# Value products 512 columns wide, four heads of one key tile together, in every second unit of an attention stage

## The chip, the cores and the metric

The kernel runs on one core of one Trainium2 chip. The metric is the device time of one execution in microseconds (us). The unchanged kernel took 1817.53 us, the median of three runs that lie between 1816.84 and 1819.52 us. The execution that the profiler recorded took 1820.88 us by the same clock, and its trace spans 1819.1 us from the first to the last instruction.

The engines are named as the profile names them. PE is the matrix engine, PEld its weight loads, DVE the vector engine, ACT the activation engine, POOL the general engine, and SP the engine that issues the DMAs.

## What is computed

There are 16 sequences. Each gets multi-head attention with 16 heads of 16 channels over 512 positions and a masked softmax. A feed-forward part with ternary weights follows, and the input is added at the end. Cut to what matters here:

```python
# x: (16, 256, 512), mask: (16, 512), T = 512 positions, H = 16 heads, Dh = 16
Q, K, V = (proj(Wq), proj(Wk), proj(Wv))            # (B, H, T, Dh)
att = jnp.einsum('bhqd,bhkd->bhqk', Q, K) * (1.0 / math.sqrt(Dh)) + b[0]
att = att * m + (1.0 - m) * NEG_INF
att = jax.nn.softmax(att, axis=-1)
y = jnp.einsum('bhqk,bhkd->bhqd', att, V)            # the value products
# then: h = silu(y Wgate) * (y Wup), rms norm, projection back, x + result
```

The change is in the last line of the attention, the product of the softmax weights with V.

## The kernel before

There are two stages one behind the other, `attention` and `feed_forward`. Only the first is changed.

In `attention` the 16 batches pass one after another. Four heads are a group, four groups a batch, and a group is the work of one step. A step has eight **units**, so a batch has 32 units, numbered 0 to 31 here. Each unit of a regular batch gives PE the same four things:

- two **max products** (`mx_ps`, line 746). For one head and 128 queries, all 512 scores are computed without the shift of the softmax, into one of two PSUM banks, `mx_ps[0]` and `mx_ps[1]` in turn. DVE takes the maximum of each (line 563, `neg_max`). A max product waits until DVE has reduced the one before last, because that one used the same bank (`max_done`, line 745);
- a pair of **score products** (`sc_ps`, line 715) for two heads of one key tile of 128 keys, into one of two pairs of banks. ACT takes their exponentials into `probs` (line 464), 1024 columns in one instruction. These scores belong to the group two steps earlier, whose maxima are known by then;
- one **value step** (`av_ps`, line 759, in `values`). For the four heads of one key tile, `vx` (keys by 32 columns: 16 value channels, a column of ones for the sum, padding) is multiplied with 256 of the 512 columns of `probs`. The four heads stand at four column tiles of the array, 32 columns each, so four products run at a time. The data is fp32, and each product appears as two matmul records in the trace, so a value step has eight. Two value steps, the left and the right half of the columns, complete a key tile, and eight complete a group. Value steps run four units (`AV_LAG`) behind the scores.

The order within a unit is max product, two scores, max product, value step. In unit 3 of each step (units 3, 11, 19, 27) the value step stands ahead of the scores instead. It is the last of its group there, and ACT copies `av_ps` out (`copy_av`, line 466) before the exponentials of that unit.

At the end of some units PE has one more task, a **turn** (`turns_of`, line 180). For the next batch these are projections of Q and K (`qk`, units 3, 6, 10, 13) and of V (`v`, units 21, 27). For the batch before, the result is turned (`y`, units 20, 23, 25, 26). The maxima are turned at units 0, 8, 16, 24. A turn waits until the one before it has been copied out of `misc` by ACT or DVE. DVE has work of its own between the reductions: copying the K tiles (`copy_k`, line 552, in units 11 and 14), scales and limits of the feed-forward weights (lines 584, 588), their sums and comparisons, and dividing the result (`y_tile`).

Batch 0 and batch 15 are written out, and a loop takes batches 1 to 14 two at a time, so it goes back six times. After batch 15 two more steps have only scores and value steps.

Every order here is written by hand: the program of each engine is the sequence of the calls, and semaphores tie the engines together. The lines that matter most for the change are these:

```python
                    if j == AV_LAG - 1:
                        probs_times_v()          # unit 3 of a step: ahead of the scores
...
                    if j != AV_LAG - 1:
                        probs_times_v()          # other units: at the end
...
                wait(pe, max_done, GH * TT * s + i - 1)   # max product i: reduction i - 2 is done
```

Of the kernel before, what the change touches and what calls it, by code (L numbers as in the profile page):

```python
# [26 lines left out]
NB, C, T = 16, 256, 512  # L27
NH, DH = 16, 16
GH = 4
NG = NH // GH  # L30
CT, TT = C // P, T // P
UNITS = 2 * TT
AV_LAG = 4
# [33 lines left out]
def attention(nc, x, mask, wq, wk, wv, b, w_gate_up, w_proj, parts_d, bias_d, y_d, wgu_d, wp_d, gu_n, gu_in):  # L67
    with ExitStack() as ctx:
# [25 lines left out]
        vx = sb("vx", [P, 2, TT, NH, 2 * DH])  # L94
# [320 lines left out]
        def _(act):  # L415
# [42 lines left out]
            def exps(group, j):  # L458
                unit = UNITS * group + j
                k, half = j // 2, j % 2  # L460
                wait(act, scored, unit + 1)
                if half == 0:
                    wait(act, av_done, UNITS * (group - 1) + 2 * k + 2)
                act.activation(probs[:, k, 2 * half:2 * half + 2, :], sc_ps[j % 2][:, :, :], ACT.Exp).then_inc(exp_done, 1)  # L464

            def copy_av(group, g):
                wait(act, av_done, UNITS * group + UNITS)
                wait(act, y_turned, TT * (group - g) // NG if isinstance(group, int) else group - g)
                act.activation(av_s[:, g, :], av_ps[:, :], ACT.Copy).then_inc(av_copied, 1)

# [151 lines left out]
        def _(pe):  # L622
# [61 lines left out]
            def step(batch, half, par, st, turns, previous, exp, av, with_max, first=False):  # L684
# [7 lines left out]
                def probs_times_v():  # L692

                    a = j - AV_LAG
                    lag = 3 if a < 0 else 2
                    if av if a < 0 else exp:
                        values(s - lag, (st - lag) % NG, par if st >= lag else 1 - par, a % UNITS,
                               batch if st >= lag else batch - 1)

                for j in range(UNITS):  # L700
                    k, hh = j // 2, j % 2
                    if with_max:
                        max_bank(s, par, st, 2 * j)
                    if j == AV_LAG - 1:
                        probs_times_v()
                    if exp:
                        group, g = s - 2, (st + 2) % NG
                        gpar = par if st >= 2 else 1 - par
                        unit = UNITS * group + j
                        if j == 0:  # L710
                            wait(pe, max_in, 48 * group + 48)
                        wait(pe, exp_done, unit - 1)
                        for h in range(2):
                            head = GH * g + 2 * hh + h
                            last = pe.matmul(sc_ps[j % 2][:, h, :], qk[gpar][0:ROWS, 1, head, P * k:P * k + P],  # L715
                                             qk[gpar][0:ROWS, 0, head, :], start=True, stop=True)
                        last.then_inc(scored, 1)
                    if with_max:
                        max_bank(s, par, st, 2 * j + 1)
                    if j != AV_LAG - 1:  # L720
                        probs_times_v()
                    if UNITS * st + j not in turns:
                        continue
                    kind, i = turns[UNITS * st + j]
                    after(*previous)
                    if kind == "max":
                        turn_max(4 * batch + i, (st - 1) % 2)
                        previous = ("max", batch, i)
                    elif kind == "qk":
                        project_qk(batch + 1, i)  # L730
                        previous = ("qk", batch + 1, i)
                    elif kind == "v":
                        project_v(i)
                        previous = ("v", batch + 1, i)
                    elif kind == "y":
                        if i == 0:
                            wait(pe, av_copied, 4 * batch)
                        turn_y(i)
                        previous = ("y", batch - 1, i)
# [6 lines left out]
                pe.matmul(mx_ps[i % 2][:, :], qk[par][0:ROW_MAX, 0, GH * st + h, P * q:P * q + P],  # L746
                          qk[par][0:ROW_MAX, 1, GH * st + h, :], start=True, stop=True).then_inc(max_scored, 1)

            def values(group, g, par, a, batch):


                k, half = a // 2, a % 2
                wait(pe, exp_done, UNITS * group + 2 * k + 2)
                if a == 0:
                    wait(pe, av_copied, group)
                    wait(pe, v_copied, 4 * batch + 4)
                cols = slice(T // 2 * half, T // 2 * (half + 1))
                for h in range(GH):
                    last = pe.matmul(av_ps[32 * h:32 * h + 32, cols], vx[:, par, k, GH * g + h, :], probs[:, k, h, cols],  # L759
                                     start=(a == 0), stop=(k == TT - 1), tile_position=(0, 32 * h),  # L760
                                     skip_group_check=True)
                last.then_inc(av_done, 1)

# [9 lines left out]
            turn_max(4 * NB - 1, 1)  # L773
            for st in range(2):
                step(NB, NB // 2, 0, st, {}, None, True, True, False)
            for a in range(UNITS - AV_LAG, UNITS):
                values(4 * NB - 1, NG - 1, 1, a, NB - 1)
            wait(pe, max_copied, 4 * NB)
            wait(pe, av_copied, 4 * NB)
            for i in range(TT):  # L780
# [378 lines left out]
```

## Time and profile before

| | |
|---|---|
| median of three runs | 1817.53 us (1816.84 to 1819.52) |
| the profiled execution | 1820.88 us, span of its trace 1819.1 us |
| PE busy | 1733.7 us, 95% of the span |
| DVE busy | 1034.3 us, 57% |
| ACT busy | 988.7 us, 54% |
| POOL busy | 787.0 us, 43% |
| value products, line 759 | 4096 matmul records, 329.8 us of busy time |
| reductions of the max products, line 563 | 1024, 679.8 us |
| one regular batch of the attention | 61.45 us (from 937.74 to 999.19) |
| attention, from its first max product to its end | from 49 to 1075 us |

A matmul row gives the start and the length of a record. The length has the pipeline's depth in it and overlaps the next record, so the time that a matmul costs PE is the distance from its start to the start of the next one. For the same reason a wait of 0.1 to 0.3 us on PE hardly shows as idle time, and has to be read from the starts.

### The profile page before, as it was taken

Reading aid. Unit: us, or ns where it says so; the run is one execution under the profiler, and the core shown is the slowest. Engines: PE = TensorE matmul, PEld = TensorE weight load, DVE = VectorE, ACT = ScalarE, POOL = GpSimd, SP = SyncE. Lnnn points to the kernel's source line nnn. Section 1 sums busy time; section 2 is a strip of 40 time slices with the busy share of each in tenths; the row PEclk is TensorE's granted clock in tenths of the full one; section 3 lists DMA queues with packets and bytes.
Section 4 is the critical chain, followed back from the end, with each engine's and each line's share of the span. In section 5 each row is a group of like instructions: output and inputs, shape, how many; then the busy total and the mean of one; then the engine's idle time right before and its main releaser. Section 6 shows DMA issues by size and latency. Waiting matters only on the chain. (4 is left out here: it accounts for less than half of the span.)

```text
span 1819.1 us, 33645 instructions
## 1 busy us (share of the span) xinstructions
PE 1733.7 (95%) x10572; PEld 1002.7 (55%) x10572; DVE 1034.3 (57%) x1712; ACT 988.7 (54%) x1453; POOL 787.0 (43%) x850
## 2 busy tenths in 40 slices
PE   3799999999999999999999989999999999999997
PEld 2333434334333343344344337888888888888886
DVE  2778878778787788788788833232323232323232
ACT  2376777677677577667677764333333333333332
POOL 4455655555555466455456312333323232324221
PEclk9799999999999999999999999999999999999998
DMA  4344334334434423433342431001101010101010
GB/s 128 114 124 128 96 121 136 94 111 130 118 99 126 133 87 123 127 112 104 118 127 88 137 102 53 24 30 41 46 24 46 23 46 23 46 23 46 0 47 23
DMA packets 147452, 151.16 MB, mean 83 GB/s; under 512 B 22700, under 2 KB 126828, under 8 KB 147340
## 3 DMA queue, kind: packets, MB, share of 16 engines
q1 hardware_dynamic: 147340, 149.52, 26.4%
q8 instruction: 89, 1.46, 0.3%
q14 instruction: 23, 0.19, 0.0%
HBM read 100.17 MB, written 48.28 MB: 82 GB/s over the span
## 5 line engine op out<-in xcount | busy, mean ns | idle before, releaser
L563 DVE TENSOR_REDUCE neg_max<-mx_ps 128x1 f32<-128x512 f32 x1024 | 679.8, 689 | 198.8 <-PE mx_ps L746 193.6
L464 ACT ACTIVATE probs<-sc_ps 128x1024 f32<-128x1024 f32 x512 | 520.0, 1021 | 236.0 <-PE sc_ps L715 235.0
L955 POOL TENSOR_TENSOR ssq<-ssq,sq 128x512 f32<-128x512 f32 x120 | 168.0, 1400 | 451.6 <-ACT sq L1003 451.6
L759 PE MATMUL av_ps<-probs,vx 128*32 128x256 f32 x4096 | 329.8, 395 | 0.0
L1031 DVE TENSOR_TENSOR h<-up_ps,silu 128x512 f32<-128x512 f32 x128 | 88.5, 692 | 412.6 <-PE up_ps L1100 341.3
L746 PE MATMUL mx_ps<-gu_n 99*128 99x512 bf16 x512 | 197.3, 392 | 26.4 <-DMA gu_n<-parts_d 16.2
L746 PE MATMUL mx_ps<-qk_odd 99*128 99x512 bf16 x512 | 198.5, 393 | 21.7 <-issue 17.1
L1001 ACT ACTIVATE hh<-h 128x512 fp32r<-128x512 f32 x128 | 80.9, 632 | 254.2 <-DVE h L1031 254.2
L1100 PE MATMUL gate_ps<-yh,wgu 128*128 128x512 f32 x512 | 199.3, 389 | 1.2 <-POOL power L944 1.2
L1088 PE MATMUL out_ps<-wp,hh 128*128 128x512 f32 x512 | 200.1, 391 | 0.4 <-DVE hl L1035 0.4
L1088 PE MATMUL out_ps<-wp,hl 128*128 128x512 f32 x512 | 199.3, 389 | 0.0
L1100 PE MATMUL gate_ps<-yl,wgu 128*128 128x512 f32 x512 | 199.2, 389 | 0.0
L1100 PE MATMUL up_ps<-yh,wgu 128*128 128x512 f32 x512 | 199.2, 389 | 0.0
L1100 PE MATMUL up_ps<-yl,wgu 128*128 128x512 f32 x512 | 199.2, 389 | 0.0
L759 PEld LDWEIGHTS av_ps<-probs,vx 128*32 128x32 f32 x4096 | 81.6, 108 | 197.9 <-issue 168.0
L995 ACT ACTIVATE silu<-gate_ps 128x512 f32<-128x512 f32 x128 | 76.7, 599 | 194.8 <-PE gate_ps L1100 194.8
L352 POOL TENSOR_TENSOR rest<-qk_f,parts 128x512 f32<-128x512 f32 x64 | 74.3, 1160 | 205.1 <-ACT parts L437 204.9
L715 PE MATMUL sc_ps<-gu_n 102*128 102x512 bf16 x512 | 158.5, 391 | 0.0
L715 PE MATMUL sc_ps<-qk_odd 102*128 102x512 bf16 x512 | 152.8, 380 | 0.2
L1035 DVE TENSOR_TENSOR hl<-h,hh 128x512 fp32r<-128x512 f32 x128 | 88.7, 693 | 88.0 <-ACT hh L1001 88.0
L746 PEld LDWEIGHTS mx_ps<-gu_n 99*128 99x128 bf16 x512 | 49.3, 97 | 138.2 <-DVE neg_max L563 82.2
L746 PEld LDWEIGHTS mx_ps<-qk_odd 99*128 99x128 bf16 x512 | 50.0, 98 | 131.5 <-DVE neg_max L563 71.1
(102 smaller groups left out, 2385.7 us busy)
## 6 DMA issues: line engine op xcount, KB each, us to landing
parts_d<-parts SPq DMA_DIRECT2D x64, 384.0 KB, 2.5
gu_n<-parts_d SPq DMA_DIRECT2D x384, 64.0 KB
qk_odd<-parts_d SPq DMA_DIRECT2D x384, 64.0 KB
xs<-in_x_dram SPq DMA_DIRECT2D x16, 512.0 KB, 3.5
wf<-in_L_ffn_w_gate_up_dram SPq DMA_DIRECT2D x32, 256.0 KB, 3.0
y_d<-y_s SPq DMA_DIRECT2D x16, 512.0 KB, 3.3
yf<-y_d SPq DMA_DIRECT2D x16, 512.0 KB, 4.3
gu_n<-in_x_dram SPq DMA_DIRECT2D x8, 1024.0 KB, 7.4
```

The lines of the kernel that those rows point to most:

```text
L464: act.activation(probs[:, k, 2 * half:2 * half + 2, :], sc_ps[j % 2][:, :, :], ACT.Exp).then_inc(exp_done, 1)
L563: dve.tensor_reduce(out=neg_max[:, par, i:i + 1], in_=mx_ps[i % 2][:, :], axis=AX.X, op=ALU.max, negate=True).then_inc(max_done, 1)
L715: last = pe.matmul(sc_ps[j % 2][:, h, :], qk[gpar][0:ROWS, 1, head, P * k:P * k + P], qk[gpar][0:ROWS, 0, head, :], start=True, stop=True)
L746: pe.matmul(mx_ps[i % 2][:, :], qk[par][0:ROW_MAX, 0, GH * st + h, P * q:P * q + P], qk[par][0:ROW_MAX, 1, GH * st + h, :], start=True, st ...
L759: last = pe.matmul(av_ps[32 * h:32 * h + 32, cols], vx[:, par, k, GH * g + h, :], probs[:, k, h, cols], start=(a == 0), stop=(k == TT - 1) ...
L955: pool.tensor_tensor(ssq[:, par, :], ssq[:, par, :], sq[:, f % 2, :], ALU.add).then_inc(ssq_done, 1)
L995: act.activation(silu[:, f % 2, :], gate_ps[f % 2][:, :], ACT.Silu).then_inc(silu_done, 1)
L1001: act.activation(hh[:, f % 2, :], h[:, f % 2, :], ACT.Copy).then_inc(hh_done, 1)
L1031: dve.tensor_tensor(h[:, f % 2, :], up_ps[f % 2][:, :], silu[:, f % 2, :], ALU.mult).then_inc(h_done, 1)
L1035: dve.tensor_tensor(hl[:, f % 2, :], h[:, f % 2, :], hh[:, f % 2, :], ALU.subtract).then_inc(hl_done, 1)
L1088: last = pe.matmul(out_ps[i][:, :], part[:, f % 2, P * i:P * i + P], wp[:, f, :], start=(f == 0 and part is hh), stop=(f == FT - 1 and par ...
L1100: last = pe.matmul(bank[f % 2][:, :], wgu[:, k, col + P * f:col + P * f + P], part[:, par, k, :], start=(k == 0 and part is yh), stop=(k = ...
```

## The change

The value step takes all 512 columns of a key tile at once instead of 256, in every unit with an even number (0, 2, 4, 6 of a step), and always at the end of the unit. Units with an odd number have none. There are half as many value steps, so the counts on the semaphore `av_done` change from 8 to 4 per group, and what waits for it on ACT changes with them. After the last batch two value steps are left over instead of four.

```diff
@@ exps, copy_av (ACT)
                 if half == 0:
-                    wait(act, av_done, UNITS * (group - 1) + 2 * k + 2)
+                    wait(act, av_done, TT * (group - 1) + k + 1)
...
             def copy_av(group, g):
-                wait(act, av_done, UNITS * group + UNITS)
+                wait(act, av_done, TT * group + TT)
@@ step (PE)
                     a = j - AV_LAG
                     lag = 3 if a < 0 else 2
-                    if av if a < 0 else exp:
-                        values(s - lag, (st - lag) % NG, par if st >= lag else 1 - par, a % UNITS,
+                    if a % 2 == 0 and (av if a < 0 else exp):
+                        values(s - lag, (st - lag) % NG, par if st >= lag else 1 - par, a % UNITS // 2,
                                batch if st >= lag else batch - 1)
...
-                    if j == AV_LAG - 1:
-                        probs_times_v()
...
-                    if j != AV_LAG - 1:
-                        probs_times_v()
+                    probs_times_v()
@@ values (PE)
-            def values(group, g, par, a, batch):
+            def values(group, g, par, k, batch):
...
-                k, half = a // 2, a % 2
                 wait(pe, exp_done, UNITS * group + 2 * k + 2)
-                if a == 0:
+                if k == 0:
...
-                cols = slice(T // 2 * half, T // 2 * (half + 1))
                 for h in range(GH):
-                    last = pe.matmul(av_ps[32 * h:32 * h + 32, cols], vx[:, par, k, GH * g + h, :], probs[:, k, h, cols],
-                                     start=(a == 0), stop=(k == TT - 1), tile_position=(0, 32 * h),
+                    last = pe.matmul(av_ps[32 * h:32 * h + 32, :], vx[:, par, k, GH * g + h, :], probs[:, k, h, :],
+                                     start=(k == 0), stop=(k == TT - 1), tile_position=(0, 32 * h),
@@ after the last step (PE)
-            for a in range(UNITS - AV_LAG, UNITS):
-                values(4 * NB - 1, NG - 1, 1, a, NB - 1)
+            for k in range((UNITS - AV_LAG) // 2, TT):
+                values(4 * NB - 1, NG - 1, 1, k, NB - 1)
```

The order that follows on PE is shown at two places. In these rows `mx_ps0` and `mx_ps1` are the two banks of the max products, `sc_ps0` and `sc_ps1` those of the scores, and a number behind an x counts instructions in a row. The first place is the last batch, units 27, 28 and 29. Before:

```order
L746 MATMUL mx_ps0<-qk_odd 128x512
L759 MATMUL av_ps<-probs,vx 32x256 x4
L715 MATMUL sc_ps1<-qk_odd 128x512 x2
L746 MATMUL mx_ps1<-qk_odd 128x512
L746 MATMUL mx_ps0<-qk_odd 128x512
L715 MATMUL sc_ps0<-qk_odd 128x512 x2
L746 MATMUL mx_ps1<-qk_odd 128x512
L759 MATMUL av_ps<-probs,vx 32x256 x4
```

Now, from the first max product of unit 27 to the first of unit 29:

```order
L743 MATMUL mx_ps0<-qk_odd 128x512
L713 MATMUL sc_ps1<-qk_odd 128x512 x2
L743 MATMUL mx_ps1<-qk_odd 128x512
L743 MATMUL mx_ps0<-qk_odd 128x512
L713 MATMUL sc_ps0<-qk_odd 128x512 x2
L743 MATMUL mx_ps1<-qk_odd 128x512
L753 MATMUL av_ps<-probs,vx 32x512 x4
L743 MATMUL mx_ps0<-qk_odd 128x512
```

Two max products now stand next to each other wherever an odd unit ends without a turn, and before this was so only behind the unit with the early value step. The second place is in the loop, on PE, units 12 and 13, behind which a projection (`misc<-xh,w_h`) stands as a turn. Before:

```order
L715 MATMUL sc_ps0<-gu_n 128x512 x2
L62 REGISTER_ALU
L746 MATMUL mx_ps1<-qk_odd 128x512
L759 MATMUL av_ps<-probs,vx 32x256 x4
L62 REGISTER_ALU
L746 MATMUL mx_ps0<-qk_odd 128x512
L62 REGISTER_ALU
L715 MATMUL sc_ps1<-gu_n 128x512 x2
L62 REGISTER_ALU
L746 MATMUL mx_ps1<-qk_odd 128x512
L759 MATMUL av_ps<-probs,vx 32x256 x4
```

Now:

```order
L713 MATMUL sc_ps0<-gu_n 128x512 x2
L62 REGISTER_ALU
L743 MATMUL mx_ps1<-qk_odd 128x512
L753 MATMUL av_ps<-probs,vx 32x512 x4
L62 REGISTER_ALU
L743 MATMUL mx_ps0<-qk_odd 128x512
L62 REGISTER_ALU
L713 MATMUL sc_ps1<-gu_n 128x512 x2
L62 REGISTER_ALU
L743 MATMUL mx_ps1<-qk_odd 128x512
L62 REGISTER_ALU
L639 MATMUL misc<-xh,w_h 128x512
```

Here the projection follows the max product directly, where a value step stood between them. The order of the reductions and of the other work on DVE is unchanged.

## Rows read from the trace of the kernel before

**Rows 1.** The page: busy time, share of the span and instructions of each engine
```profile
PE 1733.7 (95%) x10572; PEld 1002.7 (55%) x10572; DVE 1034.3 (57%) x1712; ACT 988.7 (54%) x1453; POOL 787.0 (43%) x850
```
**Rows 2.** Busy time by stretch: the columns, and one regular batch
```profile
core 0: us, PE busy (x) PEld busy (x) DVE busy (x) ACT busy (x) POOL busy (x), PEclk, DMA share, GB/s
937.74:999.19 61.45, 61.10 (x457) 24.55 (x453) 50.37 (x87) 44.54 (x62) 35.35 (x42) 1.00 0.35 106
```
**Rows 3.** Timeline of PE, a plain unit: start, length, line, tiles, count
```profile
804.59 0.39 PE L746 MATMUL mx_ps<-qk_odd 99*128 99x512 bf16 x1
804.82 0.60 PE L715 MATMUL sc_ps<-qk_odd 102*128 102x512 bf16 x2
805.25 0.38 PE L746 MATMUL mx_ps<-qk_odd 99*128 99x512 bf16 x1
805.56 0.64 PE L759 MATMUL av_ps<-probs,vx 128*32 128x256 f32 x8
806.13 0.39 PE L746 MATMUL mx_ps<-qk_odd 99*128 99x512 bf16 x1
```
**Rows 4.** Timeline of DVE in the same stretch, with the idle time before it
```profile
805.02 1.34 DVE L563 TENSOR_REDUCE neg_max<-mx_ps 128x1 f32<-128x512 f32 x2 [0.20 <-PE mx_ps L746]
```
**Rows 5.** Timeline of PE in a regular batch: units 12, 15, and 19 with 20
```profile
832.59 0.59 PE L715 MATMUL sc_ps<-qk_odd 102*128 102x512 bf16 x2
833.32 0.39 PE L746 MATMUL mx_ps<-gu_n 99*128 99x512 bf16 x1
...
839.02 0.60 PE L715 MATMUL sc_ps<-qk_odd 102*128 102x512 bf16 x2
839.70 0.39 PE L746 MATMUL mx_ps<-gu_n 99*128 99x512 bf16 x1
...
846.65 0.60 PE L746 MATMUL mx_ps<-gu_n 99*128 99x512 bf16 x2
847.09 0.59 PE L715 MATMUL sc_ps<-gu_n 102*128 102x512 bf16 x2
847.82 0.39 PE L746 MATMUL mx_ps<-gu_n 99*128 99x512 bf16 x1
```
**Rows 6.** Timeline of DVE, units 19 and 20: three reductions, and the last of them alone
```profile
847.07 1.89 DVE L563 TENSOR_REDUCE neg_max<-mx_ps 128x1 f32<-128x512 f32 x3 [0.63 <-PE mx_ps L746]
...
848.28 0.68 DVE L563 TENSOR_REDUCE neg_max<-mx_ps 128x1 f32<-128x512 f32 x1
```
**Rows 7.** Timeline of PE behind the last batch: two value steps together
```profile
1066.28 1.07 PE L759 MATMUL av_ps<-probs,vx 128*32 128x256 f32 x16
1067.29 0.61 PE L715 MATMUL sc_ps<-qk_odd 102*128 102x512 bf16 x2
```
**Rows 8.** Timeline of PE: max products around a projection, and a turn of y
```profile
815.28 0.38 PE L746 MATMUL mx_ps<-gu_n 99*128 99x512 bf16 x1
...
816.91 0.39 PE L746 MATMUL mx_ps<-gu_n 99*128 99x512 bf16 x1
...
848.71 0.66 PE L658 MATMUL misc<-ident,av_s 128*128 128x128 f32 x4
849.20 0.38 PE L746 MATMUL mx_ps<-gu_n 99*128 99x512 bf16 x1
```
**Rows 9.** Timeline of DVE, unit 11 of a regular batch
```profile
831.25 0.69 DVE L563 TENSOR_REDUCE neg_max<-mx_ps 128x1 f32<-128x512 f32 x1 [1.12 <-PE mx_ps L746]
831.85 0.68 DVE L552 SCALAR_TENSOR_TENSOR qk_f<-misc,mask_b 128x512 f32<-128x512 f32 x1
...
832.57 0.69 DVE L563 TENSOR_REDUCE neg_max<-mx_ps 128x1 f32<-128x512 f32 x1
```
**Rows 10.** Timeline of PE, a return of the loop
```profile
358.32 0.64 PE L759 MATMUL av_ps<-probs,vx 128*32 128x256 f32 x8
362.07 0.61 PE L746 MATMUL mx_ps<-qk_odd 99*128 99x512 bf16 x1 [3.12 <-issue]
```
**Rows 11.** Busy time by stretch behind that return (columns as in rows 2)
```profile
362.07:367.40 5.33, 5.33 (x25) 1.49 (x25) 2.45 (x4) 3.01 (x5) 2.12 (x2) 0.50 0.42 127
```

## The prediction

> **What bounds the kernel now.** I read the page first, for the busy engine, then the busy time by stretch, then the starts of PE and DVE in single units. The page has PE busy for 95% of the span and no other engine above 57% [rows 1]. Only the attention is changed. In a regular batch of it PE is busy for 61.10 of 61.45 us, while DVE has 50.37 and ACT 44.54 [rows 2]. So PE's own order sets the time, and what shortens it counts, as long as DVE, second at 82%, keeps up. The busy time says that DVE has room. Whether it has room at the right moment has to be read from the starts.
>
> A plain unit goes like this on PE [rows 3]: max product at 804.59, scores at 804.82, second max product at 805.25, value step at 805.56, next max product at 806.13. So a unit takes 1.54 us. From its first max product to its second are 0.66 us. The max product ahead of a value step takes 0.31 us, and the step itself 0.57. Two max products without anything between them take 0.44 us together, 846.65 to 847.09 [rows 5], so 0.22 each. The value step therefore makes the product ahead of it 0.09 us dearer, and costs 0.66 us in all.
>
> DVE starts a reduction 0.43 us after the start of its max product, 804.59 to 805.02 [rows 3, 4]. Three reductions that follow each other without a wait take 1.89 us with the last one 0.68 long [rows 6]: 0.60 us each. In plain units DVE waits 0.20 us per unit for PE [rows 4], and PE never for DVE.
>
> In three units of a batch it is the other way round [rows 5]. In unit 20 the scores begin at 847.09 and would be through at 847.52 (0.43 as in rows 3), but the max product behind them starts at 847.82, 0.30 late. The reduction that it needs began at 847.07 [rows 6]. So from the start of a reduction to the start of the max product that it releases are 0.75 us. It happens there because the early value step of unit 19 leaves two max products side by side. Unit 12 loses the same 0.30 us (833.02 against 833.32), and unit 15 loses 0.25. Before the change this is 0.85 us of a regular batch. **The change makes such a pair in every second unit**, and this decides the forecast.
>
> **The value step itself.** Two half-width steps become one. What a wide one costs is read where two narrow steps stand together: one takes 0.57 us [rows 3], two take 1.01, 1066.28 to 1067.29 [rows 7]. The second adds 0.44 us, the time of its columns alone. The wide step has the same columns in one piece, so I take 0.57 + 0.43 = 1.00 us. The bounds are 0.98, if a little of the start also goes, and 1.14, if widening saved nothing. I take the value next to the row of two together. With the 0.09 ahead, two narrow steps cost 2 x 0.66 = 1.325 us before rounding, and a wide one 1.09. That is **0.235 us less per pair of units**. There are 64 groups of four key tiles, so 256 pairs, and 60 us of PE's time go.
>
> The trace shows the entry into the value step at 0.09 us and its first piece dearer than its second. The Trainium skill, TensorEngine Tiling (Array Packing), Key Properties, says that changing the tiling mode drains the engine, which agrees with these rows. By that rule alone the 60 us would come out as gain.
>
> **What the pair of units does then.** Take an even unit's second max product as zero. It takes 0.22 us, the wide step with its entry 1.09, so the odd unit's first max product starts at 1.31. Its reduction begins 0.43 later, and releases the first max product of the next even unit 0.75 after that, at 2.49. PE itself would be there at 1.31 + 0.66 + 0.22 = 2.19, so it waits **0.30 us**. The even unit's second max product follows 0.66 later, at 3.15. The odd unit's second reduction allows that at the same time: it starts at 1.31 + 0.66 + 0.43 = 2.40 and releases at 3.15. So a plain pair takes 3.15 us where it took 3.09: **0.06 us more**, though PE works 0.235 less. The saved time turns into a wait for DVE, which itself stands idle during the long value step.
>
> The page TensorEngine Tiling (Array Packing) of the Trainium skill says, under PSUM Bottleneck, that tiling speeds up PE but not what empties PSUM, which can become the limit. The waits of rows 5 are this case.
>
> **Where the wait is covered.** It sits between an odd unit and the next even one. A turn at the end of an odd unit fills it: a projection takes 815.28 to 816.91 less 0.22, which is 1.41 us, and a turn of y 848.71 to 849.20, 0.49 us [rows 8]. Six odd units have one (3, 13, 21, 23, 25, 27). There the pair gains its 0.235 in full, and the projections in units 13 and 21, which now follow a max product and not a value step, 0.09 us each. Turns in even units cover nothing, since they come behind the value step and only lengthen the stretch in which DVE starves. The other ten odd units pay the wait.
>
> Two of the places get worse. In unit 11 `copy_k` and a scale stand between the two reductions, so the second starts 831.25 to 832.57 = 1.32 us after the first [rows 9] instead of 0.66. The second max product of unit 12 is then 0.65 us late, on top of the 0.30 of its first. The same instructions in unit 14 make it 0.6 us of waiting in all around units 15 and 16, where the general count has 0.30. Together this is 0.95 us above the ten waits. The V projections of units 21 and 27 now come sooner after the turns of y in units 20 and 26, and wait for DVE to have divided that tile. No row shows this wait; I put it at 0.25 us for the two, between 0 and 0.6.
>
> **The sum for a regular batch:** 16 x 0.235 = 3.76 less, the two projections 0.18 less, and the old waits 0.85 less. On the other side, ten waits are 3.0 more, and `copy_k` 0.95 and the V turns 0.25. The sum is 0.59 us less, and for 14 regular batches 8.3 us less.
>
> **The rest.** The loop goes back six times. PE stands still for 3.12 us there, and the granted clock is 0.50, the lower of its two levels (1.2 GHz), for the next 5.33 us [rows 10, 11]. The idle time covers the wait behind unit 31, and at the low clock PE is too slow to wait behind unit 1: up to 0.6 us less per return. Against that, unit 31 had a narrow value step that ran while the return was under way, and that work now stands ahead, up to 0.7 more. I take 0.25 less, six times: 1.5 us, with 3.6 less and 4.2 more as ends. Batch 0 has value steps in its last 12 units only, and projections of V behind two of these six pairs: 6 x 0.235 and 0.09 less, four waits or 1.2 more, so 0.3 less. The last batch has no projections, so it has 14 waits, 4.2, against its 3.76 and the old 0.85: 0.4 less. Behind it are 16 units without max products. There the two score banks tie PE to ACT as the max banks tie it to DVE, so I take 0.2 less, between 0 and 8 x 0.235 = 1.9. The counts on `av_done` cost nothing: `copy_av` is released a unit earlier than before, and the exponentials wait for products four units old. Nothing changes for SP, POOL or the DMAs, and the feed-forward is not touched. The sum is 8.3 + 1.5 + 0.3 + 0.4 + 0.2 = 10.7, so **11 us less**. The profiled execution took 1820.9 us and would take 1810. The median of 1817.5 becomes **1806.5**.
>
> **The rivals.** *The full gain.* PE never waits for DVE at the new pairs: 60 us and most of the old waits, 1757 us. DVE's share of the batch speaks for it, 50 of what would be 58 us. Rows 5 and 6 speak against it, since PE waited at just such pairs. It needs a release in 0.45 instead of 0.75 us. The rule on the drain in the Trainium skill (TensorEngine Tiling (Array Packing), Key Properties) leads here too.
>
> *The wide step is dearer than its columns.* No row has an fp32 product of 512 columns at four column tiles. Each 0.01 us of the step lies on the chain in every pair, both where PE waits (3.15 has it as a term) and where it doesn't, so it costs 256 x 0.01 = 2.6 us. The forecast's 11 us are gone at 1.04, and the kernel is slower by more than 0.2% from 1.06 on. At 1.14 it would take 1817.5 - 11 + 36 = 1843 us. The row of two steps together speaks against it, as the second cost no more than its columns.
>
> *No difference.* A term of the sum is missed by a few hundredths: the release 0.78 instead of 0.75 costs 0.03 on ten pairs of a batch, 5 us. With the returns at their bad end, the result is 1814 to 1821 us. *The change doesn't do what it says:* a product of 512 columns is still cut into two of 256. Then the row of two together holds, 1.01, and the time is 1809, inside the forecast.
>
> **How the numbers follow.** About 0.2%, 3.6 us, is what a measurement of this kernel can tell from no change. The forecast, 1799 to 1813, gets 0.64, the full gain 0.05, no difference 0.17, the dearer step 0.14. So faster is 0.69, same 0.17, slower 0.14. The range leaves out the full gain and the far half of the dearer step. Its low end of 1793 is the forecast with the returns at their good end, the step at 0.98 and the old waits a little larger. Its high end of 1822 is the step at 1.06.
>
> **What would show it.** In the changed profile a wide step should take 1.00 us from its first record to the next max product, and the entry 0.09. In plain units the starts of the first max products should be 1.97 and 1.18 us apart in turn, with 0.30 us missing between the two neighbours. Odd units with a projection should take 2.29. DVE should start 0.43 after a max product, and be idle for half a microsecond once in each pair of units. PE's busy share in a regular batch should fall, and the batch should take 60.9 us. If the neighbours start 0.22 us apart everywhere, the wait is wrong and the full gain is right. If the step takes over 1.05, the third case holds. If the plain pair is as said and the total still differs, the turns or the returns were misjudged.

## The result and the profile after

The changed kernel takes **1786.22 us** (1784.73 to 1787.48), beside 1818.53 us (1816.84 to 1820.48) for the kernel before on the same chip: a ratio of 0.9822, 95% interval 0.9807 to 0.9838. It is 32 us faster, where 11 had been forecast, and below the low end of the range, 1793 us. The profiled execution took 1787.2 us with a span of 1785.4.

First the page of after, its busy row and the queue that carries instructions. PE works 49.5 us less than in [rows 1], but the span shrinks by 33.7.

```profile
PE 1684.2 (94%) x8524; PEld 966.9 (54%) x8524; DVE 1014.1 (57%) x1712; ACT 994.2 (56%) x1453; POOL 782.6 (44%) x850
...
q8 instruction: 25, 0.41, 0.1%
```

The same line in the page of before:

```profile
q8 instruction: 89, 1.46, 0.3%
```

The busy time by stretch, one regular batch of after (columns as in rows 2). PE now lacks 2.4 us to the full stretch, where it lacked 0.35 in [rows 2]. This batch, the last before the end of the loop, takes 61.38; the 14 regular ones take 61.30 on average.

```profile
905.35:966.73 61.38, 58.95 (x324) 22.64 (x325) 49.24 (x87) 44.97 (x62) 35.05 (x42) 1.00 0.33 107
```

The timeline of PE in after, a plain pair of units, which answers to [rows 3]: the odd unit from 939.32, the even one in the middle of the row of two max products, the next odd one from 942.45.

```profile
939.32 0.38 PE L743 MATMUL mx_ps<-gu_n 99*128 99x512 bf16 x1
939.54 0.60 PE L713 MATMUL sc_ps<-gu_n 102*128 102x512 bf16 x2
939.97 0.90 PE L743 MATMUL mx_ps<-gu_n 99*128 99x512 bf16 x2
940.71 0.60 PE L713 MATMUL sc_ps<-gu_n 102*128 102x512 bf16 x2
941.15 0.38 PE L743 MATMUL mx_ps<-gu_n 99*128 99x512 bf16 x1
941.46 1.06 PE L753 MATMUL av_ps<-probs,vx 128*32 128x512 f32 x8
942.45 0.39 PE L743 MATMUL mx_ps<-gu_n 99*128 99x512 bf16 x1
```

The pair takes 942.45 - 939.32 = 3.13 us, and elsewhere 3.15. The wide step takes 941.46 to 942.45 = 0.99, and the max product ahead of it 0.31. Two max products side by side take 0.90 instead of the 0.60 of [rows 5]: there are the 0.30 us of waiting. DVE in the same stretch, with the idle time before it, does four reductions without a break and then waits for the long value step, as [rows 4] have it with two:

```profile
939.74 2.54 DVE L563 TENSOR_REDUCE neg_max<-mx_ps 128x1 f32<-128x512 f32 x4 [0.73 <-PE mx_ps L743]
942.88 2.54 DVE L563 TENSOR_REDUCE neg_max<-mx_ps 128x1 f32<-128x512 f32 x4 [0.61 <-PE mx_ps L743]
```

**Where the 33.7 us of the spans come from.** From the first max product of batch 1 to that of batch 15, before takes 890.55 us and after 858.25, so 32.3 of the 33.7 are there. In before, 14 regular batches of 61.44 are 860.2; the other 30.4 are six returns of the loop, 5.06 each [rows 10, 11]. In after, nothing is left over. The timeline of PE in after around the same return, which answers to [rows 10]: from unit 31's second max product to the first of the next batch are 0.51 us, like any other pair of neighbours.

```profile
353.15 0.38 PE L743 MATMUL mx_ps<-gu_n 99*128 99x512 bf16 x1
353.66 0.39 PE L743 MATMUL mx_ps<-qk_odd 99*128 99x512 bf16 x1
```

The branch at the end of PE's loop is visible too. Its rows give the shortest, median and longest duration in ns, then when the first and the last began. Before:

```profile
L195 PEldq COMPARE_BRANCH  x7: 76/3672/3997, 230.4 to 998.1; - x7
```

After:

```profile
L195 PEldq COMPARE_BRANCH  x7: 76/208/238, 229.9 to 965.4; - x7
```

The shortest of the seven is the one that leaves the loop. The six that go back take 3.7 us before and 0.2 after. One pass of the loop (two batches) has 2045 instructions on PE in the trace of before (904 matmuls, 904 weight loads, 237 of the sequencer) and 1533 in after (648, 648, 237): half of the value products are gone with their weight loads. The order and the width themselves leave 14 x (61.44 - 61.30) = 2 us.

The chain so far: 30.4 us from the returns, 2 from the batches, 1.3 from the rest. What the experiments have to settle is whether the returns are cheap because of the number of instructions or because of what stands around the return, and why the batch gained 0.14 us and not 0.59.

### The profile page after: what moved, and what is told of

The parts are those of the page before. It is cut to its first block and busy times, and to the rows that moved or that the text cites. A ratio compares the mean times of both kernels' runs of the same rounds, so it can differ in the third digit from the quotient of the medians.

```text
span 1785.4 us, 29591 instructions
## 1 busy us (share of the span) xinstructions
PE 1684.2 (94%) x8524; PEld 966.9 (54%) x8524; DVE 1014.1 (57%) x1712; ACT 994.2 (56%) x1453; POOL 782.6 (44%) x850
## 5 line engine op out<-in xcount | busy, mean ns | idle before, releaser
L563 DVE TENSOR_REDUCE neg_max<-mx_ps 128x1 f32<-128x512 f32 x1024 | 660.3, 685 | 188.1 <-PE mx_ps L743 185.6
L753 PE MATMUL av_ps<-probs,vx 128*32 128x512 f32 x2048 | 272.8, 605 | 0.1
L713 PE MATMUL sc_ps<-gu_n 102*128 102x512 bf16 x512 | 153.6, 381 | 0.0
L1094 PEld LDWEIGHTS gate_ps<-yh,wgu 128*128 128x128 f32 x512 | 96.1, 188 | 21.4 <-POOL power L938 1.4
```

Source lines behind the costliest of these rows:

```text
L563: dve.tensor_reduce(out=neg_max[:, par, i:i + 1], in_=mx_ps[i % 2][:, :], axis=AX.X, op=ALU.max, negate=True).then_inc(max_done, 1)
L753: last = pe.matmul(av_ps[32 * h:32 * h + 32, :], vx[:, par, k, GH * g + h, :], probs[:, k, h, :], start=(k == 0), stop=(k == TT - 1), tile ...
L1094: last = pe.matmul(bank[f % 2][:, :], wgu[:, k, col + P * f:col + P * f + P], part[:, par, k, :], start=(k == 0 and part is yh), stop=(k = ...
```

## The experiments

Each kernel was run beside the kernel before on its chip (1818.2 to 1819.0 us).

**1. The change undone in width alone.** Every wide step is cut into two of 256 columns that stand together in the even unit: the changed order, the old number of instructions. In this run the halves of the first key tile are begun one right behind the other, which makes the sums there come out differently; the work is the same, and the run serves for its time alone.

```
+ for cols in ((slice(0, T // 2), slice(T // 2, T)) if k in NARROW else (slice(0, T),)):   # NARROW: all four
      for h in range(GH):
-         ... av_ps[32 * h:32 * h + 32, :], ..., probs[:, k, h, :]
+         ... av_ps[32 * h:32 * h + 32, cols], ..., probs[:, k, h, cols]
```

> The changed kernel with each wide value step cut back into two narrow ones of 256 columns that stand together at the end of the even unit. The order in all units is that of the changed kernel, and the number of PE instructions in the loop is that of the kernel before (904 matmuls and 904 weight loads an iteration, not 648). Theory A, the number of instructions: the gain came from the six returns of the loop, which cost about 5 us each when PE's loop body is too long and nothing when it is short. Then the returns are back here, and the two narrow steps cost 0.01 to 0.02 us more than a wide one: 1786 + 30 + 3 = 1819 us, within 1814 to 1822, with branches of 3.6 to 4.0 us on PE. Rival B, the order at the end of the body: the returns became cheap because unit 31 now ends with a max product and not with a value step. Then it stays at 1786 to 1791 us, with branches of 0.2 us.

Measured: 1817.44 us, ratio 0.9992 (0.9983 to 1.0002). The plain pair stays at 1.98 + 1.18 us, and a batch without a return at 61.37 to 61.5. The returns are back, with branches of 3.5 us in the median. So the whole gain went with the width, though the plain pair became dearer by at most 0.01 us.

**2. The loop taken away from before.** PE's passes are written out; all other engines keep their loops.

```
- bodies(pe, body)
+ for n in range(NB):
+     body(n, (n + n % 2) // 2 if n % 2 == 0 else n // 2, n % 2, n == 0, n == NB - 1)
```

> The kernel before with PE's loop over batches 1 to 14 written out, so PE has no return; its order and its instructions of work are unchanged, and the other engines keep their loops. Theory A: each return cost 5.06 us (14 batches of the loop took 890.55 us where 14 regular ones of 61.44 take 860.2), so 30 us go: 1788 us, within 1785 to 1791, and what the wide steps and their order are worth by themselves is the difference to the changed kernel, about 2 us. Rival C: part of the return is other engines' work that PE would wait for anyway, or a fetch of the longer straight code takes its place: 1795 to 1818 us, with new idle time on PE.

Measured: 1788.57 us, ratio 0.9829 (0.9813 to 0.9846), and batches of 61.41 to 61.46, but for one of 62.36. The stretch of batches 1 to 14 against 890.55 us before (columns as in rows 2), and the page's queue:

```profile
107.34:968.36 861.02, 855.30 (x6333) 343.79 (x6329) 705.34 (x1205) 623.19 (x855) 494.99 (x588) 1.00 0.38 119
...
q8 instruction: 72, 1.18, 0.3%
```

Without any change of order or width, 30 us go. Instructions are still fetched (72 packets), but none of PE's waits is put down to issue any more. The granted clock is 1.00 over this stretch: the slow 5 us behind each return [rows 11] go with the standstill.

**3. How many instructions a pass may have.** The wide steps are cut in some of the four key tiles of a group only, the first key tile never. This gives passes of 2045, 1917, 1789 and 1661 instructions at one order.

```
+ PIECES = (((0, 512),), ((0, 512),), ((0, 512),), ((0, 256), (256, 512)))   # 1661
- for h in range(GH):
+ for c0, c1 in PIECES[k]:
+     for h in range(GH):
```

> The changed kernel with its value steps cut so that a group has 8 pieces again: the first key tile in one of 512 columns, the second in 256, 128 and 128, the others in two of 256, all pieces of a key tile together at the end of the even unit. PE's loop has 2045 instructions by the trace's count of one iteration (matmuls, weight loads and the sequencer's own), as the kernel before, where the changed kernel has 1533. Theory A (the returns cost 5 us each when the loop is too long): 1786 + 30 + 3 = 1819 us, within 1814 to 1822, branches of 3.5 to 4.0 us. Rival B (the order in unit 31): 1786 to 1791 us, branches of 0.2 us. The Trainium skill, Runtime: NRT & Kernel Launch, Instruction fetch mechanics, gives PE a store of 2048 instructions, filled in blocks of 256.

> The same with 7 pieces a group (the first key tile whole, the other three in two of 256), so PE's loop has 1917 instructions. Theory A with a threshold: the whole cost or none, 1789 or 1818 us; which of the two tells on which side of 1917 the threshold lies. Rival D, a cost that grows with the length between 1533 and 2045: about 1810 us, branches of 2 to 3 us. By the blocks of 256 in the Trainium skill (Runtime: NRT & Kernel Launch, Instruction fetch mechanics), 1917 instructions touch 8 or 9 blocks, depending on where the loop begins.

> The same with 6 pieces a group (two key tiles whole, two in two of 256), so PE's loop has 1789 instructions. Theory A with a threshold between 1789 and 2045: no cost, 1786 to 1789 us, branches of 0.2 us. Rival D, a cost that grows with the length: about 1802 us. By the blocks of 256 in the Trainium skill (Runtime: NRT & Kernel Launch, Instruction fetch mechanics), 1789 instructions touch 8 blocks at most, wherever the loop begins.

> The changed kernel, but in each group the value step of its fourth key tile (key tiles 3, 7, 11, 15) is cut into two 256 columns wide, one behind the other in the same unit: 1661 instructions of TensorE in one pass of the loop, where the changed kernel has 1533, the three narrower cuts 1789, 1917 and 2045, and the feed-forward's loop, whose branches cost nothing, 1610. Theory that a pass is kept whole up to some number between 1610 and 1789, and pays all or nothing: either branches of about 0.2 us and 1786 to 1789 us, or branches of about 3.6 us and 1816 to 1819 us. Rival, that the cost begins gradually between the two: branches of 1 to 2.5 us and 1795 to 1810 us.

Measured, with the median branch and the packets of the instruction queue:

| kernel | instructions in a pass | branch, ns | packets | us | ratio |
|---|---|---|---|---|---|
| changed kernel | 1533 | 208 | 25 | 1786.2 | 0.9822 |
| one key tile cut | 1661 | 208 | 26 | 1786.8 | 0.9827 |
| two cut | 1789 | 3613 | 81 | 1818.1 | 0.9994 |
| three cut | 1917 | 3402 | 82 | 1825.0 | 1.0021 |
| three cut, one of them in three | 2045 | 3707 | 89 | 1817.2 | 0.9993 |
| kernel before | 2045 | 3672 | 89 | 1818.5 | 1 |

The branch rows of 1661 and of 1789 instructions:

```profile
L196 PEldq COMPARE_BRANCH  x7: 76/208/238, 227.6 to 963.4; - x7
```

```profile
L196 PEldq COMPARE_BRANCH  x7: 83/3613/3917, 228.8 to 992.5; - x7
```

It is a step, not a slope: 31 us lie between 1661 and 1789 instructions, and beyond that the branch keeps its price, 3.4 to 3.7 us. The last cut of 2045 instructions repeats run 1 with the sums unchanged. One key tile cut or not is within the measurement, so the columns in one piece are worth almost nothing in this order. The 1917 kernel is 7 us above its neighbours in the median; its runs reach from 1814 to 1829 us. In its trace the score products wait 8.5 us for ACT, against 0.8 to 3.2 in the other cut kernels; why was not settled.

The instruction queue shows what happens at the return. In before, from the first branch of the loop to the last (230.4 to 998.1 us), it brings 60 packets, ten in each of the six passes:

```profile
q8 instruction: 60, 0.98, 0.6%
```

With 1789 instructions there are 54 (228.8 to 992.5 us):

```profile
q8 instruction: 54, 0.88, 0.5%
```

In the changed kernel (229.9 to 965.4 us) and with 1661 instructions (227.6 to 963.4 us) there is none: nothing is fetched again after the first pass. Each of the six returns of before has one packet inside its branch. It starts 1.0 to 1.1 us after the branch, takes 1.1 to 1.4 us, and the branch ends 1.4 to 1.5 us after it.

**4. The scores set apart.** The products between the max products are interleaved, so that a score product stands between any two of them.

```
+ order = (score, 0), (largest, 2 * j), (score, 1), (largest, 2 * j + 1)
+ if j % 2:
+     order = order[1], order[0], order[3], order[2]
```

> The changed kernel with the two score products of a unit set apart, so that the four max products of a pair of units stand at even distances: odd unit max, score, max, score; even unit score, max, score, max, value step. Theory of the wait: PE waits in a plain pair because two max products 0.22 us apart meet two banks that DVE frees only 1.18 us after their product began. With 0.44, 0.66, 0.44 and 1.31 us between them the shortest two in a row are 1.10, so the wait falls from 0.30 to 0.08 and a pair from 3.15 to 2.93 us. At 10 to 14 pairs in each of 15 batches this is 25 to 35 us less than the changed kernel: 1751 to 1761 us. Rival: DVE itself is the limit over a pair (four reductions and its other work), or ACT is late because the second score of a unit comes later: 1775 to 1787 us.

Measured: 1778.34 us, ratio 0.9776 (0.9759 to 0.9792), so 8 us off the changed kernel, not 25 to 35. PE in a plain pair, from one odd unit's first max product (954.42) to the next (957.51), and DVE:

```profile
954.42 0.39 PE L754 MATMUL mx_ps<-gu_n 99*128 99x512 bf16 x1
...
956.19 0.39 PE L754 MATMUL mx_ps<-gu_n 99*128 99x512 bf16 x1
956.51 1.06 PE L764 MATMUL av_ps<-probs,vx 128*32 128x512 f32 x8
957.51 0.39 PE L754 MATMUL mx_ps<-gu_n 99*128 99x512 bf16 x1
```

```profile
954.85 2.48 DVE L563 TENSOR_REDUCE neg_max<-mx_ps 128x1 f32<-128x512 f32 x4 [0.47 <-PE mx_ps L754]
```

The expectation had only the first reduction on the path. But the even unit's second max product (956.19) needs the odd unit's second reduction, and DVE begins that only 0.61 after the first: 0.43 + 0.61 + 0.74 = 1.78 us from 954.42, and 1.77 are measured. With the 1.32 behind it that is 3.09, against 3.15. So **the chain of a pair runs through two reductions in a row**, and setting the scores apart can't shorten it further. A batch gains 0.3 us by it (61.30 to 60.98). In the two profiles 4.4 us of the gain lie in batches 1 to 14 and 3.7 ahead of batch 1; no run separates what the order does there.

**5. The reduction halved.** DVE takes the maximum over 256 of the 512 columns; the other half is left out.

```
- in_=mx_ps[i % 2][:, :]
+ in_=mx_ps[i % 2][:, 0:T // 2]
```

> The changed kernel in which DVE takes the maximum over 256 of the 512 columns of a max product only, so half of the maximum is left out. It prices the wait for DVE. Theory of the wait: a reduction ends about 0.27 us sooner, so the release comes 0.48 instead of 0.75 us after its start, the wait of 0.30 us falls to 0.03 and a plain pair takes 2.87 us: 25 to 40 us less than the changed kernel, 1746 to 1761 us. Rival: the pair of 3.15 us is set by the matmuls themselves (a dearer wide step or entry): no change, 1783 to 1787 us.

Measured in a single run: 1729.9 us. PE in a plain pair, two max products side by side in the first row:

```profile
907.33 0.64 PE L743 MATMUL mx_ps<-gu_n 99*128 99x512 bf16 x2
...
908.54 1.06 PE L753 MATMUL av_ps<-probs,vx 128*32 128x512 f32 x8
909.54 0.39 PE L743 MATMUL mx_ps<-gu_n 99*128 99x512 bf16 x1
```

The pair of max products takes 0.64 and not 0.90, and a plain pair 909.54 - 906.66 = 2.88, as expected. Nothing of PE was touched. So it is DVE's reduction that PE waits for in the plain pairs. The total fell by 56 us where 25 to 40 were expected. In the two profiles 47.7 us of it lie in batches 1 to 14: about 0.27 at each of the plain pairs, and more in unit 15, where DVE has other work and which goes from 1.86 to 0.91 us. Another 8.5 lie ahead of batch 1, on which the expectation has nothing.

**6. Two turns moved.** The projections in units 6 and 10, both even, go to 7 and 11.

```
- {3: ("qk", 0), 6: ("qk", 1), 10: ("qk", 2), 13: ("qk", 3), ...
+ {3: ("qk", 0), 7: ("qk", 1), 11: ("qk", 2), 13: ("qk", 3), ...
```

> The changed kernel with two projections moved from even to odd units: the second tile of Q from unit 6 to 7, the first of K from 10 to 11, on all engines. Theory of the covered wait: a turn behind an odd unit fills the wait of 0.30 us and follows a max product instead of a value step (0.09). The pairs 6/7 and 10/11 take 4.25 instead of 4.64 us, and copy_k no longer stands between the reductions of unit 11, so unit 12 loses some of its 0.62 us: 0.8 to 1.2 us less in each of 15 batches, 1768 to 1774 us. Rival: the turns only move the wait to another pair, or copy_k in unit 12 delays as much as it did in 11: 1780 to 1788 us.

Measured: **1770.39 us**, ratio 0.9731 (0.9715 to 0.9747), in the expected range. The batch falls from 61.29 to 60.27 us. The two pairs of units with the moved turns go from 4.64 to 4.25 each, the pair 12/13 from 4.88 to 4.26, the pair 14/15 from 3.83 to 3.57; 8/9 rises from 3.25 to 3.87, as the rival had it for one pair, because the max turn in unit 8 now waits for ACT to copy the projection out of the bank that both use:

```profile
849.66 0.27 PE L654 MATMUL misc<-ident,neg_max 128*16 128x128 f32 x1 [0.55 <-ACT qk_f L430]
```

**7. All turns into odd units,** the value projections and the first turn of `y` too.

```
- 21: ("v", 0), 27: ("v", 1)         20: ("y", 0)
+ 27: ("v", 0), 29: ("v", 1)         21: ("y", 0)
```

> The changed kernel with the projections of queries and keys moved from units 6 and 10 to 7 and 11 (that alone took 1770.4 us, a batch 60.27), and in addition the value projections from 21 to 20 and 27 and the first output turn the other way round, so that the three stand in units 21 (output), 27 and 29 (value), all odd. Theory that a turn in an odd unit fills a time in which TensorE otherwise waits for VectorE's two reductions, while in an even unit it comes on top: about 0.6 us less per batch than with the two moves alone, so 1760 to 1766 us. Rival, that the value projections wait for their own operands and not for the place: 1768 to 1775 us.

Measured: 1798.80 us, ratio 0.9885 (0.9869 to 0.9902): 28 us slower than with two moves, so both expectations missed. The batch rises by 1.45 us, which is 20 of the 28; 4 more lie ahead of batch 1. DVE in units 21 and 22:

```profile
337.63 1.34 DVE L563 TENSOR_REDUCE neg_max<-mx_ps 128x1 f32<-128x512 f32 x2 [0.61 <-PE mx_ps L743]
338.89 0.69 DVE L592 TENSOR_TENSOR wbig<-wmag,wlimit 128x512 bf16<-128x512 bf16 x1
339.50 0.67 DVE L579 TENSOR_REDUCE wabs<-wmag 128x8 f32<-128x512 bf16 x1
340.10 0.24 DVE L572 RECIPROCAL rsum<-misc 128x16 f32<-128x16 f32 x1
340.37 0.42 DVE L574 TENSOR_TENSOR y_s<-misc,rsum 128x256 f32<-128x256 f32 x1
340.71 0.68 DVE L563 TENSOR_REDUCE neg_max<-mx_ps 128x1 f32<-128x512 f32 x1
```

From the second reduction of unit 21 to the first of unit 22, DVE has 1.8 us of other work: the comparison and sum of the weight cast, placed by unit number, and now the two steps of `y` as well. PE waits for that reduction's release:

```profile
341.45 0.39 PE L743 MATMUL mx_ps<-gu_n 99*128 99x512 bf16 x1 [0.90 <-DVE neg_max L563]
```

Where the value projection stood, its 1.5 us on PE had covered DVE's work. Units 20 to 23 take 8.71 us without it and 8.39 with it. The projection that now stands in unit 29 costs 1.1 us: the pair 28/29 goes from 3.15 to 4.27. So being in an odd unit was not enough; what DVE has to do around the old and the new unit decided here. Three turns were moved at once, and no run prices one alone.

**8. Moved turns and scores apart together,** once with all turns moved and once with the two.

> The kernel with the moved turns, and in it the score products set apart as in the run that did this alone (odd unit: maximum, score, maximum, score; even unit: score, maximum, score, maximum, value step), which took 8 us from the changed kernel because a plain pair went from 3.15 to 3.10 us. Theory that the two gains stand in different units and add: 1752 to 1759 us if the moved turns give 1760 to 1766. Rival, that the pairs with a turn in the odd unit now are bound by VectorE either way, so that the spread gives nothing there: within 2 us of the kernel with the moved turns alone.

> The changed kernel with only the two projections moved (units 6 and 10 to 7 and 11; that alone took 1770.4 us, a batch 60.27) and the score products set apart. By the spacings of the two runs that did one of them alone: pairs with a turn in the odd unit 1.75 + 2.51 = 4.26 in place of 1.97 + 2.29 = 4.26, nothing; five plain pairs 0.05 each less, units 8 and 14/15 0.15 to 0.25 each less, so 0.5 to 0.6 us of a batch and 1761 to 1765 us. Rival, that the moved turns have already filled every wait that the spread would shorten: 1769 to 1772 us.

Measured: 1799.39 us with all turns moved, the same as without the scores set apart (1798.80), as the rival said. With the two turns moved 1767.41 us, ratio 0.9719 (0.9703 to 0.9735): 3 us less than the moved turns alone, between the two expectations. The two intervals overlap, but the batch shows the gain: 60.27 to 60.02 us. Plain pairs give their 0.05 and units 26 to 28 0.2, but what units 8 and 14 gain, their odd neighbours lose. This is the fastest of the kernels with the whole computation.

## Why the prediction missed

**The step that failed is "The rest. The loop goes back six times ... I take 0.25 less, six times".** It took the return as a fixed price of the loop and asked only what the changed order does around it. [Rows 10, 11] were read for what the standstill covers, not for why it is there: "3.12 <-issue" says that PE waited for nothing that the profile shows, and the change takes away a quarter of the instructions in a pass on PE. The term was -1.5 with ends of -3.6 and +4.2; it measured -30.4. Runs 1 and 2 show both directions, the old width brings the returns back and straight code removes them, and run 3 shows on what it depends: the number of PE's instructions in one pass, somewhere between 1661 and 1789. The kernel before also had a hint in it: the feed-forward's loop on PE has 1610 instructions in a pass, and its branches cost 0.2 us.

The standstill is PE fetching its loop again: the packets of run 3 come in every pass where the branch costs 3.4 to 3.7 us, and in none where it costs 0.2. What the traces don't show is why the limit lies where it does, and no run moved the place where the loop begins. The Trainium skill, Runtime: NRT & Kernel Launch, Instruction fetch mechanics, says that PE's store holds 2048 instructions and is refilled in blocks of 256. The same section of the Trainium skill says that a taken branch whose target isn't in "the current 2-page window" forces a fetch of the target before execution can continue. The trace agrees in kind. In size it differs: passes of 1533 and 1661 instructions, longer than two blocks, go back without a fetch, and 1789, an eighth below 2048, already pay in full. The measurement decides.

**The direction came out right by luck.** Without the returns, 3.3 of the 33.7 us are left, 2 of them in the batches, where the sum had 8.3. That is less than the 3.6 us that the prediction itself needs to tell a change from none.

**The plain pair was right.** The prediction had 1.97 and 1.18 us in turn, 0.30 us missing between neighbours, a wide step of 1.00 and an entry of 0.09; the rows after have 1.97, 1.18, 0.30, 1.00 and 0.09. Odd units with a projection of queries and keys take 2.27 to 2.29, as said. Run 5 shows that DVE's reduction is the cause. Cutting the step in two (run 3, one key tile) costs 0.6 us in all, inside the measurement, as the row of two together had it.

**The batch gained 0.14 us where the sum had 0.59.** Two terms were too small. *Units 14 to 16* were put at 0.60 us of waiting; there are 0.99. PE and DVE in after:

```profile
933.40 0.39 PE L743 MATMUL mx_ps<-gu_n 99*128 99x512 bf16 x1
...
935.59 0.60 PE L713 MATMUL sc_ps<-qk_odd 102*128 102x512 bf16 x2
936.57 0.39 PE L743 MATMUL mx_ps<-gu_n 99*128 99x512 bf16 x1 [0.38 <-DVE neg_max L563]
937.24 0.39 PE L743 MATMUL mx_ps<-gu_n 99*128 99x512 bf16 x1 [0.28 <-DVE neg_max L563]
```

```profile
932.81 1.24 DVE L592 TENSOR_TENSOR wbig<-wmag,wlimit 128x512 bf16<-128x512 bf16 x1
933.97 0.67 DVE L579 TENSOR_REDUCE wabs<-wmag 128x8 f32<-128x512 bf16 x1
934.57 0.68 DVE L563 TENSOR_REDUCE neg_max<-mx_ps 128x1 f32<-128x512 f32 x1
935.16 0.67 DVE L552 SCALAR_TENSOR_TENSOR qk_f<-misc,mask_b 128x512 f32<-128x512 f32 x1
935.83 0.68 DVE L563 TENSOR_REDUCE neg_max<-mx_ps 128x1 f32<-128x512 f32 x1
```

The products of units 14 and 15 were taken into account, and `copy_k` in unit 14, but not the comparison and the sum of the weight cast in unit 13. Nor does the comparison keep its length: it took 0.97 us there before and takes 1.24 now. Before, the value step and the projection of unit 13 hid them, and DVE even waited for unit 14's first product, as the same place in the trace of before has it:

```profile
837.68 0.69 DVE L563 TENSOR_REDUCE neg_max<-mx_ps 128x1 f32<-128x512 f32 x1 [0.20 <-PE mx_ps L746]
```

Without the value step the first reduction of unit 14 begins at 934.57 where 0.43 after its product would be 933.83 (933.40 + 0.43). `copy_k` follows, and so unit 15's second max product starts at 936.57 where PE was there at 936.03 (935.59 + 0.44), 0.54 late, and unit 16's first at 937.24 where 0.22 behind it was expected, 0.45 more. *The V projections* were put at 0.25 us for the two; they take 2.59 and 2.50 instead of 2.29, so 0.51. The reason given is in the rows of the first: the tile of `y` is still being divided when the bank is wanted, and the projection starts at 947.15 where 946.96 (946.74 + 0.22) was due.

```profile
946.74 0.38 PE L743 MATMUL mx_ps<-gu_n 99*128 99x512 bf16 x1
947.15 0.39 PE L648 MATMUL misc<-w_h,xh 128*128 128x256 f32 x1
```

```profile
946.67 0.42 DVE L574 TENSOR_TENSOR y_s<-misc,rsum 128x256 f32<-128x256 f32 x1
```

Both terms together are 0.65 us, 0.2 more than the 0.45 that is missing; the difference is spread over the other units in hundredths. The second wait of unit 12 came out at 0.62 (2.59 - 1.97), where 0.65 was put. So 6 us of the forecast were too optimistic in the batches, and 29 too pessimistic at the returns. Of the small terms, the last batch with what follows it in the attention fell by 0.1 us (75.60 to 75.48), where 0.6 was put, and batch 0 can't be judged: it takes 55.4 to 60.9 us in the profiles of the kernels with the whole computation.

**The rivals.** The full gain at 1757 lies 29 us below the result, and its reason did not hold: PE does wait at the new pairs. The dearer step fell with the 0.99 us of the wide step. That the change doesn't do what it says fell too: line 753 has 2048 records of 512 columns, where line 759 had 4096 of 256. No difference, at 1814 to 1821, lies 28 us or more above the result, but without the returns the kernel would have come out there. A rival that was not there, that the shorter loop no longer stalls, would have given 1818 - 30 = 1788 without anything else.

## What to carry to other kernels

When a wait is put down to issue at the same place in every pass of a loop, suspect the loop's code before the work around it. Look whether the instruction queue brings packets in every pass, count the instructions of one pass on that engine, compare them with a loop in the same trace whose branch is cheap, and price the edit by how many instructions it takes away. When the instructions of a busy engine are put together, the other engine's gap moves too: list everything that the second engine runs between the two instructions that bound the pair, also what is placed there by a number and has nothing to do with the change. And a turn that fills a wait in one unit may have covered something else in the old one.

## What the runs showed of the hardware that was not expected

- The price of going back in this loop is all or nothing in the number of instructions on PE: 0.2 us a branch up to 1661, 3.4 to 3.7 us from 1789, where with the low clock behind it a return costs 5 us. Straight code of 16 batches has no such cost at all (1788.6 us), with 72 packets of instructions fetched.
- DVE's reductions of 512 columns come 0.60 us apart when their products are ready early, so two in a row are a floor under a chain that releases banks in turn (run 4).
- One and the same instruction of DVE varies with what POOL runs. The comparison on 128x512 takes 0.68 us where POOL runs nothing at its start. In unit 13 of after, where it starts at 932.81, POOL is in the middle of an instruction that ends at 933.50 (932.33 + 1.17), and the comparison ends 0.55 us after that:

```profile
932.33 1.17 POOL L356 TENSOR_TENSOR parts<-rest,parts 128x512 bf16<-128x512 f32 x1
```

  In the same unit of before, POOL's instruction ends 0.42 us after the comparison starts, and the comparison takes 0.97. No run moved POOL's work, so that it is the cause is argued from these rows, not tried.
